# Rotary scratch of its own for a query, and earlier turns of the summed outputs, in a fused attention and expert kernel

### What does this kernel compute?

```python
q = _rms_norm(x @ wq_a.T, q_norm_w) @ wq_b.T          # 32 heads of 128 + 64
q_nope, q_pe = q[..., :128], q[..., 128:]
q_pe = _apply_rope(q_pe, cos, sin)                    # r1 = x1*cos - x2*sin, r2 = x1*sin + x2*cos
k_pe = _apply_rope(k_pe, cos, sin)                    # one key for all heads
scores = (q_nope @ k_nope.T + q_pe @ k_pe.T) * scale  # causal mask
out = softmax(scores) @ v
x = x + _layernorm(out @ wo.T)
x = x + _layernorm(expert_ffn(_layernorm(x)))         # top 2 of 16 low-rank experts
```

### What was edited?

The exchanged halves go to a scratch of their own (`rope_swap`) and so does the cosine product (`rope_cos`); both lie in the halves of the cosine and sine tables that were not used. GpSimd takes the cosine product first, which needs the copied query alone, and waits for both exchanges after it. The sine product is written over the query's rotary rows, and the split waits for the scores of the head before last. The two turns of the summed outputs go to entries 5 and 7 on TensorE and ScalarE, 6 and 8 on VectorE. The diff, without the same edit of `rotate` for the first query on VectorE, which has four steps instead of three:

```diff
@@ -58,7 +58,7 @@
 SLOTS = 3
 LAG = 5
 INVERT_AT, NORM_AT = (9, 2), (10, 3)
-SUMS_AT = {"pe": (6, 9), "act": (6, 8), "dve": (7, 9)}
+SUMS_AT = {"pe": (5, 7), "act": (5, 7), "dve": (6, 8)}
 FIRST_BANK = (0, 6)
 SUMS_BANK = 7
 
@@ -189,7 +189,8 @@
     qh, ql = zip(*(carve(x.bitcast(F16), SEQ, SEQ) for x in qv))
     parts = carve(parts.bitcast(F16), *[2 * n for n in spans])
     turned = [x.rearrange("p (k s) -> p k s", s=P) for x in carve(turned.bitcast(F16), *[2 * n for n in spans])]
-    first_swap = on
+    rope_swap, rope_cos = cos_d[0:ROPE, :], sin_d[ROPE:P, :]
+    sin_q, cos_q = sin_d[0:ROPE, :], cos_d[ROPE:P, :]
     on = tiles(on, NT)
 
     x_in, xn, xT_h, xT_l, pj, an, kk, rt = carve(
@@ -351,7 +352,7 @@
 
         load_x(0, 0)
         sp.dma_start(tiles(wp_raw, KC), by_chunk(io["wp"])).then_inc(wp_loaded, 16)
-        for dst, src in ((cos_d[ROPE:P, :], io["cos_d"]), (sin_d[ROPE:P, :], io["sin_d"]), (qscale, io["q_norm"]),
+        for dst, src in ((cos_q, io["cos_d"]), (sin_q, io["sin_d"]), (qscale, io["q_norm"]),
                          (kvw, io["kv_norm"].broadcast_to([P, KL]))):
             sp.dma_start(dst[:], src[:]).then_inc(consts_loaded, 16)
         load_tables()
@@ -493,20 +494,23 @@
             split(n, we_raw[:, ds(k * HID, HID)], we_parts[:, ds(k * 2 * HID, HID)],
                   we_parts[:, ds(k * 2 * HID + HID, HID)])
 
-        def rotate(b, n, a):
+        def rotate(b, n, a, start=False):
 
 
             rows = slice(ROPE, P)
-            pool.wait_ge(q_ready, n)
+            pool.wait_ge(q_copied, n + 1)
+            pool.tensor_tensor(rope_cos, qf[rows, :], cos_q, ALU.mult).then_inc(q_step, 1)
+            pool.wait_ge(q_step, n * 4 + (1 - 4 * (b + 1)))
             pool.wait_ge(q_swapped, n + 1)
             pool.wait_ge(q_swapped_dve, n - b)
-            pool.tensor_tensor(qv[a][rows, :], qv[a][rows, :], sin_d[rows, :], ALU.mult)
-            pool.tensor_tensor(qf[rows, :], qf[rows, :], cos_d[rows, :], ALU.mult).then_inc(q_step, 1)
-            pool.wait_ge(q_step, n * 3 + (1 - 3 * (b + 1)))
-            pool.tensor_tensor(qf[rows, :], qf[rows, :], qv[a][rows, :], ALU.add).then_inc(q_step, 1)
-            pool.wait_ge(q_step, n * 3 + (2 - 3 * (b + 1)))
+            pool.tensor_tensor(qf[rows, :], rope_swap, sin_q, ALU.mult).then_inc(q_step, 1)
+            pool.wait_ge(q_step, n * 4 + (2 - 4 * (b + 1)))
+            pool.tensor_tensor(qf[rows, :], qf[rows, :], rope_cos, ALU.add).then_inc(q_step, 1)
+            pool.wait_ge(q_step, n * 4 + (3 - 4 * (b + 1)))
+            if not start:
+                pool.wait_ge(scores_filled, n * RINGS - RINGS)
             pool.tensor_tensor(qh[a][:, :], qf[:, :], one.broadcast_to([P, SEQ]), ALU.mult).then_inc(q_step, 1)
-            pool.wait_ge(q_step, n * 3 + (3 - 3 * (b + 1)))
+            pool.wait_ge(q_step, n * 4 + (4 - 4 * (b + 1)))
             pool.tensor_tensor(ql[a][:, :], qf[:, :], qh[a][:, :], ALU.subtract).then_inc(q_ready, 1)
 
         def split_latents(t, g):
@@ -552,7 +556,7 @@
         for b in range(BATCH):
             for g in range(NGROUP):
                 rope_keys(b * NGROUP + g, g)
-            rotate(b, b * NH + 1, 1)
+            rotate(b, b * NH + 1, 1, start=True)
             if b == 0:
                 pool.wait_ge(ffn_w_loaded, 2 * 16)
                 split(0, war_raw, war_parts[:, 0:KC * AR], war_parts[:, KC * AR:])
@@ -685,7 +689,7 @@
         def exchange(n, a):
 
             act.wait_ge(q_copied, n + 1)
-            act.activation(qv[a][LOW_HALF, :], qf[HIGH_HALF, :], ACT.Copy).then_inc(q_swapped, 1)
+            act.activation(rope_swap[0:ROPE // 2, :], qf[HIGH_HALF, :], ACT.Copy).then_inc(q_swapped, 1)
 
         def first_query(b):
 
@@ -697,8 +701,8 @@
                 act.activation(qf[:, cols], ps[:, FIRST_BANK[0] + c, :], ACT.Copy,
                                scale=1.0 / WSCALE).then_inc(copied, 1)
                 act.wait_ge(copied, n)
-                act.activation(first_swap[LOW_HALF, cols], qf[HIGH_HALF, cols], ACT.Copy)
-                act.activation(first_swap[HIGH_HALF, cols], qf[LOW_HALF, cols], ACT.Copy).then_inc(swapped, 1)
+                act.activation(rope_swap[0:ROPE // 2, cols], qf[HIGH_HALF, cols], ACT.Copy)
+                act.activation(rope_swap[ROPE // 2:, cols], qf[LOW_HALF, cols], ACT.Copy).then_inc(swapped, 1)
 
         def entry(b, p, first, e, last):
             kind, a, _ = ENTRIES[e]
...
         def exchange(n, a):
 
             dve.wait_ge(q_copied, n + 1)
-            dve.tensor_copy(qv[a][HIGH_HALF, :], qf[LOW_HALF, :]).then_inc(q_swapped_dve, 1)
+            dve.tensor_copy(rope_swap[ROPE // 2:, :], qf[LOW_HALF, :]).then_inc(q_swapped_dve, 1)
 
         def invert(b, p, a):
```

More of the change, by code:

```diff
@@ L823, in _ @@
         a_chain, rows_chain = InOrder(dve, a_dve, 1 + 4), InOrder(dve, a_rows_dve, 4)
-        rotate_chain = InOrder(dve, rotate_step, 3)
+        rotate_chain = InOrder(dve, rotate_step, 4)
         n_chain, r_chain, z_chain = InOrder(dve, n_dve, 2 * 5 + 2), InOrder(dve, r_dve, 6), InOrder(dve, z_dve, 5 + 1)
@@ L958, in rotate @@
                 dve.wait_ge(swapped, count)
-                dve.tensor_tensor(first_swap[rows, cols], first_swap[rows, cols], sin_d[rows, cols], ALU.mult)
-                rotate_chain.step(dve.tensor_tensor(qf[rows, cols], qf[rows, cols], cos_d[rows, cols], ALU.mult))
-                rotate_chain.step(dve.tensor_tensor(qf[rows, cols], qf[rows, cols], first_swap[rows, cols], ALU.add))
+                rotate_chain.step(dve.tensor_tensor(rope_cos[:, cols], qf[rows, cols], cos_q[:, cols], ALU.mult))
+                rotate_chain.step(dve.tensor_tensor(qf[rows, cols], rope_swap[:, cols], sin_q[:, cols], ALU.mult))
+                rotate_chain.step(dve.tensor_tensor(qf[rows, cols], qf[rows, cols], rope_cos[:, cols], ALU.add))
                 rotate_chain.step(dve.tensor_copy(qh[0][:, cols], qf[:, cols]))
```

### What does the profiler show before the change?

How to read it: one execution, slowest core, us unless ns; L and a number is a source line. 1 busy time by engine, 2 the same in 40 slices (tenths; PEclk the granted TensorE clock), 3 DMA queues, 4 the chain that set the end, 5 groups by cost and what they waited for, 6 DMA issues and landing times.

```text
span 1471.2 us, 35638 instructions
## 1 busy us (share of the span) xinstructions
PE 1241.6 (84%) x12848; PEld 760.2 (52%) x12848; DVE 1083.6 (74%) x1826; ACT 986.5 (67%) x1901; POOL 778.5 (53%) x408
## 2 busy tenths in 40 slices
PE   6797887888888887999986788888888888799996
PEld 4344554555555554444553455555555555544553
DVE  6548888888888888245577788888888888724555
ACT  6438888888998998011125889988998999701111
POOL 2108999996777774011112777767676767301111
PEclk9759999999999999999998999999999999899999
DMA  8459988888887889500100798888888788850000
GB/s 280 147 174 192 162 185 160 184 174 162 158 163 153 163 155 154 184 1 15 71 22 15 137 157 163 162 157 159 160 156 163 153 163 155 151 177 1 15 14 29
DMA packets 631411, 196.62 MB, mean 134 GB/s; under 512 B 612800, under 2 KB 618048, under 8 KB 630464
## 3 DMA queue, kind: packets, MB, share of 16 engines
q1 hardware_dynamic: 631360, 195.94, 64.0%
HBM read 37.36 MB, written 7.50 MB: 30 GB/s over the span
## 4 chain that ended last, share of the span: by engine, by line
issue 35%; POOL 22%; DVE 16%; ACT 12%; PE 10%; SPq 3%; DMA 1%; DVEq 0%; POOLq 0%; ACTq 0%
DVE nmax L948 7%; ACT ps L714 6%; POOL work L506 5%; POOL work L504 5%; POOL work L508 4%; ACT work L721 4%; POOL work L510 3%; DVE big L988 2%; DVE work L1004 2%; PE ps L1222 2%; PE ps L1218 1%; PE ps L1256 1%; SPq L383 1%; SPq L380 1%; DVE work L968 1%
## 5 line engine op out<-in xcount | busy, mean ns | idle before, releaser
L1004 DVE SCALAR_TENSOR_TENSOR work<-ps,work 128x1024 f16<-128x1024 f32 (+1 forms) x320 | 356.2, 1113 | 100.7 <-ACT work L721 98.4
L714 ACT ACTIVATE ps<-ps,nmax 128x512 f32<-128x512 f32 (+7 forms) x512 | 365.1, 714 | 70.5 <-DVE nmax L948 67.9
L948 DVE TENSOR_REDUCE nmax<-ps 128x1 f32<-128x512 f32 (+7 forms) x512 | 367.0, 748 | 40.7 <-PE ps L1260 40.2
L1256 PE MATMUL ps<-akT,work 128*128 128x512 f16 (+3 forms) x768 | 253.3, 330 | 89.3 <-POOL work L510 56.9
L721 ACT ACTIVATE work<-ps 128x1024 f16<-128x1024 f32 (+1 forms) x320 | 300.4, 939 | 37.5 <-ACT ps L714 3.0
L1300 PE MATMUL ps<-lat,work 128*128 128x64 f16 x2304 | 237.6, 194 | 62.8 <-DVE big L988 50.3
L503 POOL TENSOR_TENSOR work<-work,sin_d 64x1024 f32<-64x1024 f32 x62 | 145.9, 2353 | 261.9 <-DVE work L968 173.5
L1300 PEld LDWEIGHTS ps<-lat,work 128*128 128x128 f16 x2304 | 209.4, 98 | 95.6 <-issue 78.5
L1259 PE MATMUL ps<-akT,work 128*128 128x512 f16 (+3 forms) x768 | 252.0, 328 | 0.0
L1260 PE MATMUL ps<-akT,work 128*128 128x512 f16 (+3 forms) x768 | 251.7, 328 | 0.0
L1302 PE MATMUL ps<-lat,work 128*128 128x64 f16 x2304 | 237.9, 194 | 0.0
(11 more groups left out here) (157 smaller groups left out, 2101.8 us busy)
## 6 DMA issues: line engine op xcount, KB each, us to landing
work<-work SPq DMA_TRANSPOSE x640, 3.2
big<-in_x SPq DMA_DIRECT2D x4, 1024.0 KB, 6.6
big<-in_wot SPq DMA_DIRECT2D x8, 512.0 KB, 4.4
work<-in_wot SPq DMA_DIRECT2D x8, 512.0 KB, 5.1
work<-in_x SPq DMA_DIRECT2D x8, 512.0 KB, 5.2
work<-split_weights SPq DMA_DIRECT2D x2, 2048.0 KB, 14.2
out<-work SPq DMA_DIRECT2D x8, 512.0 KB, 2.8
work<-split_weights SPq DMA_DIRECT2D x2, 1184.0 KB, 8.2
```

The costliest lines, as they stand in the source:

```text
L714: ins = act.activation(scores_of(e)[:, lo:hi], scores_of(e)[:, lo:hi], ACT.Exp, bias=nmax[:, k:k + 1], accum_out=rsum[:, a, i:i + 1])
L948: ins = dve.tensor_reduce(nmax[:, k:k + 1], scores_of(e)[:, lo:hi], AX_X, ALU.max, negate=True)
L1004: dve.scalar_tensor_tensor(out=parts[j][:, cols:2 * cols], in0=scores_of(e)[:, 0:cols], scalar=PSCALE, in1=parts[j][:, 0:cols], op0=ALU.mu ...
L1256: pe.matmul(out, qh[a][:, at], akT_h[:, 2, keys], start=True, stop=False)
```

### What were the times without the change?

| what | value |
| --- | --- |
| median of 3 runs | 1464.19 us (1458.52 to 1475.27) |
| profiled execution, its time | 1473.07 us |
| profiled execution, its span | 1471.2 us |
| TensorE (PE) busy, whole span | 1241.6 us (84%) |
| VectorE (DVE) busy, whole span | 1083.6 us (74%) |
| ScalarE (ACT) busy, whole span | 986.5 us (67%) |
| GpSimd (POOL) busy, whole span | 778.5 us (53%) |
| one steady pair, 408.50 to 438.20 us (29.70 us) | PE 25.08, DVE 25.72, ACT 26.92, POOL 22.07 us busy |

### What was predicted before the run?

The prediction took the loop between TensorE, VectorE and ScalarE to set the pace. Over some 30 pairs the shorter rotation's gain and the earlier sums' loss nearly cancel, in sum about +2 us: 1466 us, range 1446 to 1483.

### Faster or slower?

The edit cost 4.5% of the run time.

The changed kernel takes 1531.79 us (median of 4 runs, 1531.43 to 1533.82); the kernel before takes 1461.36 us beside it. The ratio is 1.0447, 95% interval 1.0386 to 1.0507: slower by about 4.5%. The profiled execution took 1531.69 us, its span is 1529.8 us.

The account below looks back on a forecast made before the run.

Parts of the forecast that it names:

- What bounds the kernel: Steady pair, about 29.7 us: the TensorE, VectorE and ScalarE loop sets the pace; GpSimd's rotation runs beside it.
- The rotation 1.6 us shorter: GpSimd's rotation: early cosine product ends the sine product about 1.6 us earlier, removes TensorE's 1.3 us wait, gains 0.1 to 0.3 us per pair.
- That VectorE's half of the exchange stays as long as it was: VectorE's copy in the rotation: no longer copy counted; sine product's end put at 410.5 + 2 x 2.35 + two gaps.
- The earlier sums cost 0.2 to 0.3 us a pair: Subtraction (0.68 us) ahead of VectorE's wide maximum: maximum some 0.4 us later, ScalarE idles, about 0.2 to 0.3 us per pair lost.
- The early pairs gain a little: Early pairs, where GpSimd also splits weights: a gain of a few microseconds at most.

### Why was the prediction wrong?

The main cause: GpSimd's early cosine product runs at the very time of VectorE's copy for the exchange, and that copy does not proceed beside it. It takes 2.01 us instead of 0.69 us, twice in a pair, on the engine whose row maxima ScalarE is waiting for. With the cosine product put behind the exchange, and all else of the change kept, the copy is back at 0.68 us and the kernel at 1.0043 times the time of before (0.9995 to 1.0091), instead of 1.0447.

The size follows from this. VectorE's busy time in a steady pair rises by 2.65 us (28.37 against 25.72), which is two copies of 1.32 us more. The pair gets 2.24 us longer (31.94 against 29.70). In the early pairs, where GpSimd also splits weights, the loss is smaller: from the first exchange copy to the seventeenth, eight pairs, it is 252.5 us against 243.5, 1.1 us a pair. From the first to the last exchange copy the first batch takes 476.1 us instead of 451.4 and the second 477.8 instead of 447.7, together 54.8 us of the 58.6 by which the two profiled executions differ (spans of 1529.8 and 1471.2 us). The medians differ by 70 us. The kernel before was profiled in one of its longer executions (1473.07 us, where its runs go from 1457.67 to 1475.27), and where the other 12 us come from is not shown.

The steps of the prediction, one by one:

- **What bounds the kernel: held for the changed kernel, open for the one before.** It said that the loop between TensorE, VectorE and ScalarE sets the pace and GpSimd's rotation runs beside it. In the kernel before, the chain that ended last still went through GpSimd for 22% of the span. In the changed kernel TensorE's wait for GpSimd is gone from a steady pair (1.3 us before), and the time still rose, because a VectorE instruction in that loop got longer.
- **The rotation 1.6 us shorter: missed in size.** The cosine product did start as soon as the query's copy was out. But the exchange it ran beside ended later, so GpSimd then waited another 0.71 us before the sine product. The prediction had the second product, which is the cosine product before and the sine product after the change, end 1.6 us earlier; counted from the end of the query's copy it ended after 5.49 us instead of 6.47, 1.0 us earlier. From the end of the query's copy to the end of the rotation it was 13.08 us before (410.45 to 423.53) and 12.18 us after (409.58 to 421.76), 0.9 us less.
- **That VectorE's half of the exchange stays as long as it was: this is the step that failed.** The prediction, without saying so, counted the exchange as unchanged and gave the new overlap with the cosine product no price. The copy took 2.01 us beside that product instead of 0.69, 2.65 us a pair on VectorE. The trace of before already had the price: there the same copy took 1.28 us when it began inside a GpSimd subtraction, and ended 0.54 us after it.
- **The earlier sums cost 0.2 to 0.3 us a pair: nearly right.** In the changed kernel a pair took 31.95 us, and 31.70 with the sums put back, at the same granted clock: 0.25 us. Put into the kernel before alone, they made a pair some 0.15 us longer, and the time 1.0038 times that of before (0.9987 to 1.0089), which can't be told from no change. There ScalarE's wait of 0.53 us at the wide exponential of the second half is what the prediction had described as about 0.4.
- **The early pairs gain a little: wrong.** The first eight lose 1.1 us each, and the exchange copy is longer there too: up to 2.43 us, where it took at most 1.33 before the change.

The mechanism fits what the Trainium skill states. The Trainium skill's page "SBUF — State Buffer", in the section "Who interferes with whom", says that VectorE's second pair of SBUF ports is GpSimd's only one, taken as a lock for a whole instruction by whichever came first, and that a copy may need both pairs, whereas a reduce on this chip never does. The traces agree: the copy ended 0.54 to 0.56 us after the cosine product it began in, and the same move as a reduce took 1.21 us each time, inside a cosine product in 60 of 62 cases. The Trainium skill's page "VectorE: DVE Perf Modes", in the section "Mode 2×_2P — use both read ports for one tensor", says that a one-input instruction on SBUF can stream the two halves of its tensor through both read ports, two results per cycle. The traces point that way: 0.69 us for the copy beside 1.21 us for the reduce, a factor of 1.8.

What stays open is what the early cosine product would be worth with an exchange as short as the copy and free of GpSimd. With the exchange as a reduce it kept its early start, but VectorE had 1.05 us a pair more to do and the kernel took 1.0081 times the time of before, so a gain, if there is one, is hidden in that sum. Moving VectorE's half to ScalarE was not tried.

### What carries over to other kernels?

Before an instruction of GpSimd is moved, look at what VectorE does in the new place: here that was a copy between SBUF tiles, the later of the two waited for the other, and a short copy on the critical engine took the rest of a long GpSimd instruction on itself. A reduce that moved the same data did not wait. The trace showed this not as idle time or as a wait but as a longer instruction (2.01 us instead of 0.69), so compare minimum, median and maximum of one line, and look where the long ones fall. A GpSimd engine with time to spare is no reason to start it early; here its work began 1.7 us sooner after the query's copy (0.08 us behind it instead of 1.80) and cost 1.3 us on VectorE in each steady rotation.

### What did the runs show of the hardware that was not expected?

- A VectorE copy of 32 x 1024 fp32 between SBUF tiles took 0.68 us alone. In the changed kernel, where 61 of the 62 copies began inside a GpSimd product of 2.35 us, it took a median of 2.01 us and at most 2.50 us. The end of each of the 61 followed the end of the product by 0.54 to 0.56 us (112.23 after 111.69, 412.56 after 412.01), as it did behind a GpSimd subtraction in the kernel before (184.62 after 184.08).
- A reduce over one element, with the same input and output, took 1.21 us in all 62 cases, 60 of them wholly inside a GpSimd product.
- It goes the other way too: where the copy began first, the cosine product took 2.69 us instead of 2.35 (once in the changed kernel; with the sums put back twice, 2.78 and 2.69 us).
